# A four-layer decoder: ScalarE's order of work in the last attention

### What does this kernel compute?

```python
# 16 heads of 8 features; SCALE = sqrt(8)
q  = heads(layernorm(x) @ Wq)
kv = ctx @ Wkv
k, v = heads(kv[..., 0]), heads(kv[..., 1])
q = layernorm8(q, g, b) * SCALE       # over the 8 features of each head
k = layernorm8(k, g, b)
attn = softmax(q @ k.T)
x = x + (merge(attn @ v) @ Wp + bp)
```

### What was edited?

In ScalarE's loop of the last attention the exponentials of the fourth bank move ahead of the copies of the normalised heads (`leave_both`), and the square of the heads of batch `k + 3` moves ahead of the copies of turned banks 2 and 3 and of the values. No instruction is added or dropped, and no other engine's program changes.

```diff
                         if left > 3:
                             leave_tokens(k + 3)
                         if left > 1:
-                            for r in range(QUADS - 1):
+                            for r in range(QUADS):
                                 exponentiate(k + 1, r)
                         if left > 2:
                             leave_both(k + 2)
+                        if left > 3:
+                            square_heads(k + 3)
                         if left > 1:
-                            exponentiate(k + 1, QUADS - 1)
                             copy_turned(k + 1, 2)
                         if left > 2:
                             leave_values(k + 2)
-                        if left > 3:
-                            square_heads(k + 3)
                         if left > 1:
                             copy_turned(k + 1, 3)
```

### What does the profiler show before the change?

One profiled execution on the slowest core, in us unless ns is written; L12 is line 12 of the kernel. 1 busy time (PEld: TensorE's weight loads), 2 busy tenths in 40 slices (PEclk: granted clock), 3 DMA queues, 4 the chain that ended last, 5 costly groups with the idle time before them and its releaser, 6 DMA issues. The chain is left out here.

```text
span 2974.0 us, 67779 instructions
## 1 busy us (share of the span) xinstructions
PE 2516.1 (85%) x22988; PEld 1951.1 (66%) x22988; DVE 2095.0 (70%) x3939; ACT 1626.1 (55%) x4127; POOL 351.6 (12%) x812
## 2 busy tenths in 40 slices
PE   4787888878788749997999997998857777799999
PEld 3565655656555536676999995666435556699997
DVE  6999999999999878885111116887878876533333
ACT  3666666666666427774344434776137776344443
POOL 0000000000000001112000000111025554000000
PEclk9898898989889769997999998999879998899999
DMA  2000000000000000000000000000000000000001
GB/s 88 2 3 2 2 3 2 3 2 3 2 2 3 1 2 9 9 9 15 8 14 7 15 0 4 9 10 8 0 7 14 14 14 14 4 11 11 11 11 32
DMA packets 41865, 28.04 MB, mean 9 GB/s; under 512 B 8656, under 2 KB 37840, under 8 KB 41808
## 3 DMA queue, kind: packets, MB, share of 16 engines
q1 hardware_dynamic: 41808, 27.29, 3.1%
HBM read 25.18 MB, written 2.10 MB: 9 GB/s over the span
## 5 line engine op out<-in xcount | busy, mean ns | idle before, releaser
L1815 DVE SCALAR_TENSOR_TENSOR X<-pb,expert_space,X 128x128 f32<-128x128 f32 x768 | 216.3, 344 | 585.7 <-PE pb L964 585.3
L1105 ACT ACTIVATE attention_space<-pb,nmax 128x128 f32<-128x128 f32 x2048 | 559.2, 416 | 69.6 <-DVE nmax L1439 59.7
L1289 ACT ACTIVATE expert_space<-pb,expert_space 128x512 f32<-128x512 f32 x512 | 324.3, 687 | 469.1 <-PE pb L953 446.5
L650 PE MATMUL pb<-cst,attention_space 128*128 128x128 f32 x2048 | 376.1, 313 | 177.0 <-ACT attention_space L1105 176.1
L964 PEld LDWEIGHTS pb<-expert_space 128*128 128x128 f32 x4096 | 484.5, 192 | 33.4 <-DVE X L1815 18.6
L964 PE MATMUL pb<-expert_space 128*128 128x128 f32 x4096 | 485.9, 275 | 19.4 <-ACT expert_space L1289 19.4
L1391 DVE COPY_PREDICATED attention_space<-attention_space 128x1552 f32<-128x1552 uint8 (+2 forms) x192 | 447.7, 2332 | 7.7 <-DVE attention_space L1382 1.8
L650 PEld LDWEIGHTS pb<-cst,attention_space 128*128 128x128 f32 x2048 | 250.6, 156 | 282.5 <-ACT attention_space L1105 266.5
L953 PE MATMUL pb<-XTs,w1s 128*128 128x512 f32 x1536 | 395.8, 402 | 1.0 <-POOL w1s L504 1.0
L953 PEld LDWEIGHTS pb<-XTs,w1s 128*128 128x128 f32 x1536 | 277.4, 189 | 53.0 <-issue 2.1
L1446 DVE TENSOR_REDUCE nmax<-pb 128x4 f32<-128x512 f32 x384 | 238.5, 683 | 45.8 <-PE pb L696 36.1
(11 more groups left out here) (223 smaller groups left out, 3792.6 us busy)
## 6 DMA issues: line engine op xcount, KB each, us to landing
ctxb<-ctx_t SPq DMA_DIRECT2D x128, 64.0 KB, 1.7
expert_space<-f_w SPq DMA_DIRECT2D x16, 256.0 KB, 2.7
expert_space<-f_w SPq DMA_DIRECT2D x32, 128.0 KB, 2.0
ctxv<-ctx_t SPq DMA_DIRECT2D x32, 64.0 KB, 1.7
out<-X SPq DMA_DIRECT2D x8, 256.0 KB, 2.4
wat<-attn_w SPq DMA_DIRECT2D x1, 768.0 KB
attention_space<-iota_in SPq DMA_DIRECT2D x1, 516.0 KB, 6.0
wf<-f_w SPq DMA_DIRECT2D x1, 512.0 KB
```

What stands on the lines that cost most here:

```text
L650: t = nc.tensor.transpose(pbank[4 + r % 2][:, j * S:(j + 1) * S], prob[:, QH * r + j, :], ident)
L1105: e = nc.scalar.activation(prob[:, h, :], src, ACT.Exp, bias=nmax[:, h:h + 1])
L1289: nc.scalar.activation(hT[g % 2][:, c, :], pbank[(g * nch + c) % H_BANKS][:, :], ACT.Gelu, bias=b1b[p][:, c:c + 1]).then_inc(e_gelu, 1)
L1815: a = V.scalar_tensor_tensor(X[:, b, :], pbank[4 + g % Y_BANKS][:, t * D:(t + 1) * D], WGT[:, bass.ds(2 * pair + (b * n + p), 1)], X[:, b, ...
```

### How long did it take before?

| what | value |
|---|---|
| median of the runs | 2971.93 us |
| profiled execution: its own time, its span | 2976.0 us, 2974.0 us |
| mean granted TensorE clock | 0.921 |
| busy share of the span: PE, DVE, ACT, POOL | 85%, 70%, 55%, 12% |
| the squares of the last attention (x32), first and last start | 2198.1 us, 2483.9 us |
| exponentials there, 2240 to 2460 us (24 batches): busy, mean of one | 104.6 us, 394 ns |

### What did the forecast say?

The prediction took a ring of waits across engines, not one engine's busy time, to bound the last attention's period. Saving 0.39 us in each of 29 periods gave 11 us, hence 2961 us, between 2955 and 2972.5 us.

### Faster or slower?

Run time went down by 0.51%.

| what | before | after |
|---|---|---|
| median of the runs, same chips | 2974.86 us | 2960.88 us |
| lowest and highest | 2971.8 to 2988.66 us | 2958.94 to 2961.14 us |
| profiled execution: its own time, its span | 2976.0, 2974.0 us | 2959.5, 2957.5 us |
| first and last square of the last attention | 2198.1, 2483.9 us | 2196.1, 2465.4 us |
| period in the steady part | 9.15 us | 8.65 us |

The ratio of the times is 0.9949, with a 95% interval of 0.9934 to 0.9963: half a per cent faster. More runs of the kernel before are in this comparison than stood ahead of the prediction, so its median is 2974.86 us here and not 2971.93 us.

What follows compares the result with a forecast made beforehand.

Steps and rivals of the forecast that it cites:

- The ring through the square: Last attention: square, VectorE's norms, GpSimd's twelve root steps, then scaled heads through TensorE and ScalarE set the 9.15 us period.
- The free place for the exponentials: ScalarE ahead of the heads' copies: the fourth bank's exponentials, 1.14 us, just fit into 1.23 us of idle time.
- The size of the gain: VectorE's first norm step: the ring gains only its 0.40 us wait for the square; period about 8.76 us, 11 us total.
- The time: Whole kernel: 2961 us predicted, between 2955 and 2972.5 us; chance 0.93 of staying within 1%.
- The scores keep up: VectorE's maxima, which waited 0.21 us for scores: TensorE's fourth turn is released earlier, so the scores should keep up.
- The rival of GpSimd's own gap: GpSimd ahead of the roots: 1.64 us is its own issue, so the period stays, 2972 us; no separate chance given.
- The way to slower: ScalarE: exponentials miss the idle time, delaying heads' copies 1.1 us each period, about 3004 us; over 1% slower: chance 0.04.

### Why was the prediction right, and what it mis-sized?

The main cause of the outcome: the last attention repeats in rings, closed rounds of steps on several engines of which each waits for the one in front, and the longest ring is the period. The change shortens two of them at once. The first goes through the square, the norms and the roots, and falls from 9.15 to 8.65 us. The second goes through the heads' copies, the scores, the maxima and the scaling of the heads; before the change the scores in it wait for the fourth bank's exponentials and their turn, after it for the expanded keys, and it falls from 8.9 to 8.55 us. Over 27 steady periods 0.50 us gives 13.5 us; that two of these ran in part at a lower granted clock and took 10.0 us in the record of the kernel before, and in that of the kernel after none did, is 1.8 us more; the first and last periods of the stage give the other 1.2 of the 16.5 us between the two profiled executions. The medians of the runs differ by 14 us. The length of the second ring is seen with the roots cut from twelve steps to eight (which computes them less exactly), 1.3 us of work less: then the kernel before repeats every 8.90 to 8.95 us, and on top of the change the period fell only from 8.65 to 8.55 us (2956.36 us).

- **The ring through the square.** The prediction said that the period is set by the way from the square over VectorE's norms, GpSimd's twelve root steps, the scaled and turned heads and back. The chain of waits of the kernel before goes through the roots, and with four of the twelve steps left out the kernel before became 9.7 us faster (2966.28 us). That step held.
- **The free place for the exponentials.** They were said to fit into ScalarE's 1.23 us of idle time ahead of the heads' copies without delaying these. They did: the copies start 1.42 us behind the scaling of the heads in both kernels. They fit with almost no slack: the last one ends 0.07 us before the copies start.
- **The size of the gain.** VectorE's wait of 0.40 us was taken as all that the ring could gain, for a period of 8.76 us and 11 us in total. The gain was 0.50 us in each period. This is the term that was mis-sized. The idle time is counted from the end of the instruction in front, but instructions overlap when nothing holds the second: the norm's first step starts 0.26 us behind the start of the tokens' step, which lasts 0.34 us. In the kernel before, the distance was 2272.61 - 2271.87 = 0.74 us; 0.74 - 0.26 = 0.48 us is what the ring could gain (the two lines below). The Trainium skill, VectorE: DVE Perf Modes, section "Two Vector instructions with no wait between them", says that a held instruction starts only when all earlier ones have finished, and that a wait does not count as an instruction in its rule of what is held; the trace agrees, with an overlap of 0.08 us at a wait that was already over.

```profile
2271.87 0.35 DVE L1365 TENSOR_SCALAR xb<-X,mean,rstd 128x128 f32 x1
...
2272.61 0.42 DVE L1474 TENSOR_REDUCE qk_t<-attention_space 128x32 f32<-128x256 f32 x1 [0.40 <-ACT attention_space L1046]
```

- **The time.** 2961 us was forecast and 2960.88 us measured, which is closer than the sum deserved, by luck. The sum was laid on 2971.93 us, and the comparison puts the kernel before at 2974.86 us: 11 us off the one and 14 us off the other meet at the same place.
- **The scores keep up.** It was said that VectorE's maxima, which follow the norms, would find the scores in time because the fourth turn on TensorE (the turning of the fourth bank's exponentials, ahead of those scores) comes earlier as well. This is the half that was least argued and that matters most. With the square moved behind the exponentials, and these left in place, the maxima waited 0.75 us for the scores and the kernel took 2971.92 us, 5.6 us less than before instead of 14. With the square put ahead of the exponentials, it took 3007.68 us, 30 us more. With both moved, the scores start 0.35 us sooner behind the scaling of the heads and the norms 0.49 us sooner, so the maxima wait 0.37 instead of 0.21 us; the ring through the scores was 0.24 us the shorter one, so this cost nothing. The scores now wait for the expanded keys, not for the turn. It was also said that the period would stay if the scores came no sooner; with the square alone moved behind the exponentials it fell to 9.07 us.
- **The rival of GpSimd's own gap.** The chain of waits books 1.64 us ahead of the roots as issue. If that were GpSimd's own time, the gap could not shrink. It shrank from 1.42 to 0.93 us when the norms came 0.49 us earlier. The wait was a real one.
- **The way to slower.** It named a delay of the heads' copies by the exponentials, 1.1 us in each period, which did not happen. There was another that the prediction did not see: with the exponentials alone moved the period is 8.88 us at full clock, but the kernel took 2995.36 us, 18 us more than before, since 15 of its 29 steady periods ran in part at a lower granted clock (0.84 over 20 us of them). TensorE waits 1.86 us for the scaled heads there. In the whole change that wait is 1.61 us and no steady period is long.

What stays open is what brings the low clock. The record of one execution for each kernel shows long periods where TensorE's wait for the scaled heads is 1.86 us (15 of 29) and 1.76 us (two, in the kernel before), and none where it is 1.67, 1.61, 1.59 or 1.51 us. But the 14 other periods of the same kernel, with 1.83 to 1.89 us, stayed short. And with the square put ahead of the exponentials three periods were long, though that wait is 1.51 us: there the clock fell behind another wait, of 1.56 us for the exponentials, and the scores took 1.99 instead of 1.14 us. So the length of one wait does not decide alone. With the exponentials alone moved and the roots cut to eight steps, the kernel took 2958.66 us and no period was long. That shortens the wait (to 1.59 us) and the period together, so it shows that the order of ScalarE is not enough to bring the low clock, and not which of the two does.

### What carries over to other kernels?

In a software pipeline over several engines, list the rings and their lengths: here 9.15 and 8.9 us before and 8.65 and 8.55 us after. Taking one wait away gives only the distance to the next ring, or less than nothing when it lengthens that one. A reordering pays if every instruction goes where its input has landed and its engine is idle; compare start with start, not idle time with idle time, to size it. And where TensorE's granted clock falls in some iterations, look at the period of each one and not at the mean: here half of a good change brought the low clock, 18 us slower, and looked bad by itself. A chain of waits names one path; where two are within 0.1 us, shorten one in an experiment to see which holds the period.

### What did the runs show of the hardware?

- The granted clock fell again and again inside a loop in which TensorE's matmuls wait less than 2 us at a time. With the exponentials alone moved it was 0.84 over 20 us of long periods, and matmuls took up to 1.8 times as long (four turns 1.06 us against 0.60 us), which made a period of 8.88 us one of 10.4 us. The Trainium skill, TensorE: Matmul & The Clock Gate, section "HAM oscillation — how this bites in real kernels", tells of a loop in which a wait of some 3 to 5 us in each round, for a DMA, puts the clock down anew. The trace agrees that this can happen round after round, in runs of up to six periods with full ones between, but here behind waits of 1.9 us and less, for other engines.
- ScalarE's exponentials overlap more than their lengths say: in the kernel after, one of 128 columns is 415 ns long on average, and sixteen in a row take 4.23 us, 264 ns for each. The Trainium skill, ScalarE: Activation LUTs, section "What ACT_TABLE_LOAD costs", gives an overlap of about 93 ns for activations in a row; here it is some 150 ns (415 ns less 4.23 us / 16 = 264 ns), and the measurement decides.
